# Normalising the attention context with the head dimension on partitions, turned through memory

**Profiler page.** How to read it: one execution, slowest core, us unless ns; L and a number is a source line. 1 busy time by engine, 2 the same in 40 slices (tenths; PEclk the granted TensorE clock), 3 DMA queues, 4 the chain that set the end, 5 groups by cost and what they waited for, 6 DMA issues and landing times.

```text
span 983.3 us, 26839 instructions
## 1 busy us (share of the span) xinstructions
PE 885.0 (90%) x7436; PEld 537.8 (55%) x7436; DVE 738.0 (75%) x1890; ACT 662.1 (67%) x1398; POOL 561.2 (57%) x835
## 2 busy tenths in 40 slices
PE   1378999999898899899999999999999999999983
PEld 0134554555455455466666666666666666666552
DVE  4187989899888887687788778778778778778532
ACT  0217787778767667677777777777777777776750
POOL 7656666666642434347647656656656656655454
PEclk9978999999999999899999999999999999999995
DMA  4833333333235335445546545646546546544120
GB/s 142 298 96 104 97 100 94 105 82 103 83 88 138 89 100 161 118 140 174 166 138 175 165 132 178 166 132 179 164 132 179 164 134 179 160 129 143 48 82 11
DMA packets 158708, 129.47 MB, mean 132 GB/s; under 512 B 15620, under 2 KB 142724, under 8 KB 158612
## 3 DMA queue, kind: packets, MB, share of 16 engines
q1 hardware_dynamic: 154580, 126.87, 45.5%
q10 hardware_dynamic: 4032, 1.58, 0.6%
HBM read 87.70 MB, written 40.68 MB: 131 GB/s over the span
## 4 chain that ended last, share of the span: by engine, by line
PE 71%; DVE 10%; issue 6%; ACT 5%; POOL 3%; DMA 2%; SPq 2%; ACTq 1%; DVEq 1%; POOLq 0%
PE ps_c L931 17%; PE ps_t L947 15%; PE ps_s L959 13%; PE ps_f L1054 6%; PE ps_f L1048 6%; PE ps_m L1033 3%; PE ps_p L999 3%; DVE nmax L834 3%; PE ps_p L1009 2%; ACT prob L648 2%; PE ps_m L977 2%; SPq L454 1%; DVE xn L778 1%; DVE xh L778 1%; ACT qk L709 1%
## 5 line engine op out<-in xcount | busy, mean ns | idle before, releaser
L834 DVE TENSOR_REDUCE nmax<-ps_s 128x2 f32<-128x512 f32 x768 | 513.2, 678 | 154.7 <-PE ps_s L959 149.6
L648 ACT ACTIVATE prob<-ps_t 128x512 f32<-128x512 f32 x768 | 444.9, 599 | 207.7 <-PE ps_t L947 197.7
L959 PE MATMUL ps_s<-kst,qst 96*128 96x256 bf16 x1536 | 301.8, 279 | 14.1 <-DVE nmax L834 8.7
L947 PE MATMUL ps_t<-qst,kst 100*128 100x512 bf16 x768 | 295.7, 386 | 7.1 <-ACT prob L648 5.0
L959 PEld LDWEIGHTS ps_s<-kst,qst 96*128 96x128 bf16 x1536 | 141.8, 99 | 146.2 <-DVE nmax L834 48.9
L931 PE MATMUL ps_c<-prob,vx 128*32 128x256 f32 x3072 | 207.3, 388 | 0.0
L947 PEld LDWEIGHTS ps_t<-qst,kst 100*128 100x128 bf16 x768 | 74.4, 97 | 106.6 <-issue 51.1
L931 PEld LDWEIGHTS ps_c<-prob,vx 128*32 128x32 f32 x3072 | 81.2, 109 | 69.4 <-issue 28.7
L547 POOL TENSOR_TENSOR rem<-qk,parts 128x512 f32<-128x512 f32 x48 | 55.5, 1157 | 97.7 <-ACT parts L710 97.7
L1048 PE MATMUL ps_f<-y1T,wp 128*128 128x256 f32 x256 | 68.2, 390 | 2.5 <-ACT hid L685 1.9
L723 ACT ACTIVATE csb<-ps_c 128x512 f32<-128x512 f32 x96 | 57.5, 599 | 18.3 <-PE ps_c L931 17.8
(11 more groups left out here) (131 smaller groups left out, 1140.7 us busy)
## 6 DMA issues: line engine op xcount, KB each, us to landing
parts_s<-parts SPq DMA_DIRECT2D x576, 64.0 KB, 2.1
wp<-wp_d SPq DMA_DIRECT2D x32, 579.0 KB, 3.9
qst<-parts_s SPq DMA_DIRECT2D x96, 192.0 KB, 3.6
kst<-parts_s SPq DMA_DIRECT2D x48, 384.0 KB, 4.4
rows<-row_d SPq DMA_DIRECT2D x32, 384.0 KB, 4.4
wq<-wq_d SPq DMA_DIRECT2D x32, 193.0 KB, 2.3
mod<-mod_s SPq DMA_DIRECT2D x16, 384.0 KB, 7.2
bv<-row_d SPq DMA_DIRECT2D x32, 64.0 KB, 3.2
```

Of the source, the lines that this page charges most:

```text
L648: a.activation(prob[:, c % 8], ps_t[c % 2][:], ACT.Exp, scale=SCALE).then_inc(s_exp, 1)
L834: ve.tensor_reduce(nmax[:, (m if c >= LAG else m + 1) % 2, t, 2 * r:2 * r + 2], ps_s[c % 2][:].rearrange("p (h k) -> p h k", h=2), AX.X, A ...
L947: te.matmul(ps_t[c % 2][:], kst[m][0:KROWS, r, t * P:(t + 1) * P], qst[m][0:KROWS, r].rearrange("p o s -> p (o s)"), start=True, stop=True ...
L959: last = te.matmul(ps_s[c % 2][:, o * S:(o + 1) * S], qst[i][0:MROW, r, o, t * P:(t + 1) * P], kst[i][0:MROW, r], start=True, stop=True)
```

**Starting point.**

| what | value |
|---|---|
| median of 3 runs | 983.93 us (982.86 to 986.18) |
| profiled execution, span | 983.3 us |
| TensorE busy | 885.0 us, 90% |
| VectorE busy | 738.0 us, 75% |
| ScalarE busy | 662.1 us, 67% |
| GpSimd busy | 561.2 us, 57% |
| mean granted TensorE clock | 0.973 of full speed |
| moved by DMA | 129.47 MB, 132 GB/s |

**Computes.**

```python
mod = (silu(c) @ wmod).reshape(16, 6, 1, 128)      # sa, ca, ga, sb, cb, gb
h = layernorm(x) * (1 + ca) + sa
x = x + ga * attention(h)                          # its own layer norm, softmax, out projection, residual
h = layernorm(x) * (1 + cb) + sb
x = x + gb * experts(h)

def attention_core(q, k, v):                       # the part that the change touches
    probs = softmax(q @ k.T / sqrt(8))             # per head
    ctx = probs @ v
    return ctx.reshape(B, S, 128) @ W_out.T + b_out

def experts(h):
    gate_logits = h.mean(axis=1) @ gate_w.T + gate_b
    _, top_idx = top_k(gate_logits, 2)
    # sum over the two chosen experts of softmax weight * encoder_layer(h, expert)
```

**Patch.** The sums of the softmax and the unnormalised context go to DRAM from `csb`. The sums come back as a 128x32 tile, VectorE takes their reciprocals, and these go out and come back spread over the eight lanes of each head (`rwide`). The context comes back with its 128 lanes dense in `cnT`, VectorE multiplies the two, and the out projection reads the product. The rows of the out projection's weights are put in the order of those lanes on the host. All transposes of the context, and the copy to `cnT`, are gone.

The q parts are now written in three transfers and the k parts in three, where twelve stored both. The q memory holds zeros between the heads, written once at the start, and a stacked tile is loaded whole, zeros included, in one transfer where two wrote its halves. The row of maxima is loaded in one transfer instead of two.

```diff
-SLOTS = [(0, 0), (0, 1), (0, 2), (1, 0), (1, 1), (2, 0)]
+RUNS = [(0, 3), (1, 2), (2, 1)]
+SLOTS = sum(n for _, n in RUNS)
...
 SLOTS_A = {
-    "last quad": 1, "v": 2, "context back 0": 3, "max turn": 5, "context back 1": 7, "h turn": 8,
-    "context turn": 10, "q, k": 11, "out": 12, "x turn": 12,
+    "last quad": 1, "v": 2, "max turn": 5, "h turn": 8,
+    "q, k": 11, "out": 12, "x turn": 12,
...
-    "context out": 11, "q out": 12, "k out": 13, "x out": 14,
-
-    "vx": 3, "norm": 3, "h sums": 4, "divide 0": 5, "h norm": 6, "divide 1": 8, "x sums": 10, "residual": 13,
+    "context store": 3, "q out": 12, "k out": 13, "x out": 14,
+
+    "vx": 3, "norm": 3, "h sums": 4, "reciprocals": 6, "h norm": 6, "x sums": 9, "divide": 11, "residual": 13,
 SLOTS_F = {
-    "last quad": 1, "v": 2, "context back 0": 3, "x turn": 4, "max turn": 6, "hidden 0": 7, "context back 1": 7,
-    "q, k": 8, "context turn": 11, "hidden 1": 10, "out": 13, "ffn 0": 15, "ffn 1": 15,
+    "last quad": 1, "v": 2, "x turn": 4, "max turn": 6, "hidden 0": 7,
+    "q, k": 8, "hidden 1": 10, "out": 13, "ffn 0": 15, "ffn 1": 15,
...
-    "context 0": 11, "context out": 11, "relu 1": 13, "max load": 13,
-    "last residual": 0, "last join": 3, "norm": 2, "vx": 3, "last norm": 6, "divide 0": 5, "divide 1": 7,
+    "context 0": 11, "context store": 2, "relu 1": 13, "max load": 13,
+    "last residual": 0, "last join": 3, "norm": 2, "vx": 3, "last norm": 6, "reciprocals": 5, "divide": 11,
...
 SyncE
+            def store(n, which):
+                slot = 0
+                for a, count in RUNS:
+                    if which == 0:
+                        lanes = q_s[n * QLANES + slot * HD:n * QLANES + (slot + count) * HD]
+                        sp.dma_start(lanes.rearrange("(i d) (k e s) -> (d k) i e s", d=HD, e=2, s=S)[:, :, 0],
+                                     parts[:, n, 0, a].rearrange("p s -> p () s").broadcast_to([P, count, S])).then_inc(s_store, 16)
+                    else:
+                        lanes = k_s[n, 2 * HD * slot:2 * HD * (slot + count)]
+                        sp.dma_start(lanes.rearrange("(i l) (r s) -> (l r) i s", l=2 * HD, s=S),
+                                     parts[:, n, 1, 0:count]).then_inc(s_store, 16)
+                    slot += count
+            def reciprocals_turn(w):
+                sp.wait_ge(s_rden, w + 1)
+                ge(sp, s_rwide, 16 * w)
+                sp.dma_start(den_s.rearrange("j (c n) -> (j c) n", n=VW), dens[:]).then_inc(s_rst, 16)
+                sp.wait_ge(s_cst, 64 * (w + 1))
+                ge(sp, s_op, w)
+                sp.dma_start(cnT[:], ctx_s[0:HD].rearrange("d j n -> (d j) n")).then_inc(s_cu, 16)
+                sp.wait_ge(s_rst, 16 * (w + 1))
+                wide = den_s.rearrange("j (g s) -> (j g) s", s=S)
+                sp.dma_start(rwide[:], wide.rearrange("h s -> () h s").broadcast_to([HD, NH, S])).then_inc(s_rwide, 16)
 SyncE, a step
+                if f.post == 'f':
+                    load_wp(u - 1 - UA, (m + 1) % 2, (m + 3) % RING)
                 if f.stack:
                     sp.wait_ge(s_parts, a + 1)
-                    store(a, n, 0, 4)
-                if f.post == 'f':
-                    load_wp(u - 1 - UA, (m + 1) % 2, (m + 3) % RING)
-                if f.stack:
-                    store(a, n, 4, STORES)
+                    store(n, 0)
+                    store(n, 1)
+                if f.post:
+                    reciprocals_turn(u - 1)
                 if f.ahead == 'f':
                     load_wq(u + 5 - UA, (m + 1) % 2)
...
-                    for odd in range(2):
-                        rows_o = slice(HROWS * odd, HROWS * (odd + 1))
-                        sp.dma_start(qst[i][rows_o, :, odd, :], parts_s[n, 0, rows_o]).then_inc(s_stack, 16)
-                    sp.dma_start(kst[i][0:MROW], parts_s[n, 1]).then_inc(s_stack, 16)
+                    sp.dma_start(qst[i][0:MROW].rearrange("p r o s -> p (r o s)"), wide_rows(n * QLANES, QLANES)).then_inc(s_stack, 16)
+                    sp.dma_start(kst[i][0:MROW].rearrange("p r s -> p (r s)"), k_s[n]).then_inc(s_stack, 16)
 ScalarE
+                    if due(f.post, "context store", c):
+                        act.wait_ge(s_C, 2 * w + 2)
+                        ge(act, s_rst, 16 * w)
+                        act.dma_start(dens[:], csb[HD:P:VW].rearrange("p g s -> p (g s)")).then_inc(s_dens, 16)
+                        ge(act, s_cu, 16 * w)
+                    for j in range(4):
+                        if due(f.post, "context store", c - j):
+                            act.dma_start(ctx_s[:, j], csb[VW * j:VW * j + HD + 1].rearrange("p g s -> p (g s)")).then_inc(s_cst, 16)
-                    if due(f.post, "context out", c):
-                        act.wait_ge(s_cnT, w + 1)
-                        ge(act, s_op, w)
-                        a.activation(cnT[:], ps_p[:, 0:S], ACT.Copy).then_inc(s_cnTe, 1)
 VectorE
-                    if due(f.post, "divide 0", c) or due(f.post, "divide 1", c):
-                        tile = int(due(f.post, "divide 1", c))
-                        dve.wait_ge(s_ctr, 2 * w + tile + 1)
-                        rden_done = ch.mark(ve.reciprocal(rden[:, tile], cv[:, :, HD]))
+                    if due(f.post, "reciprocals", c):
+                        dve.wait_ge(s_dens, 16 * (w + 1))
+                        ve.reciprocal(dens[:], dens[:]).then_inc(s_rden, 1)
+                    if due(f.post, "divide", c):
+                        dve.wait_ge(s_cu, 16 * (w + 1))
+                        dve.wait_ge(s_rwide, 16 * (w + 1))
+                        ve.tensor_tensor(cnT[:], cnT[:], rwide[:], ALU.mult).then_inc(s_cnTe, 1)
...
-                        ve.tensor_tensor(cn[:, tile].rearrange("p (h d) -> p h d", d=HD), cv[:, :, 0:HD],
-                                         rden[:, tile].rearrange("p h -> p h ()").broadcast_to([P, NH, HD]),
-                                         ALU.mult).then_inc(s_cn, 1)
 TensorE
-                    if due(f.post, "context back 0", c) or due(f.post, "context back 1", c):
...
-                        for g in range(QUADS):
-                            last = te.transpose(ps_p[:, g * P:(g + 1) * P], csb[:, g, t * P:(t + 1) * P], ident[:])
-                        last.then_inc(s_ctr, 1)
                     if due(f.post, "out", c):
                         pe.wait_ge(s_cnTe, w + 1)
+                        ge(pe, s_var["r"], w)
-                    if due(f.post, "context turn", c):
-                        pe.wait_ge(s_cn, 2 * w + 2)
-                        for t in range(NT):
-                            last = te.transpose(ps_p[:, t * P:(t + 1) * P], cn[:, t], ident[:])
-                        last.then_inc(s_cnT, 1)
```

More of the change, by code:

```diff
@@ L46 @@
 SCALE = float(HD) ** -0.5
-SLOTS = [(0, 0), (0, 1), (0, 2), (1, 0), (1, 1), (2, 0)]
+RUNS = [(0, 3), (1, 2), (2, 1)]
+SLOTS = sum(n for _, n in RUNS)
 PARTS = 3
-HROWS = len(SLOTS) * HD
-MROW = 2 * HROWS
+MROW = 2 * SLOTS * HD
 KROWS = MROW + 4
@@ L61 @@
 RING = 4
-STORES = 2 * len(SLOTS)
+STORES = 2 * len(RUNS)
+LANE = 2 * PAIRS * 2 * S
+SECOND = (2 * PAIRS - 1) * S
+QLANES = SLOTS * HD
 WQC = 3 * D + 2
@@ L221, in program @@
         mod_s = nc.dram_tensor("mod_s", [B, 6 * D], F32, kind="Internal").ap()
-        parts_s = nc.dram_tensor("parts_s", [2, 2, MROW, PAIRS, S], BF16, kind="Internal").ap()
-        mrow_s = nc.dram_tensor("mrow_s", [2, 2, PAIRS, S], BF16, kind="Internal").ap()
+        q_s = nc.dram_tensor("q_s", [2 * QLANES + 2, LANE], BF16, kind="Internal").ap()
+        k_s = nc.dram_tensor("k_s", [2, MROW, PAIRS * S], BF16, kind="Internal").ap()
+        ctx_s = nc.dram_tensor("ctx_s", [HD + 1, 4, QUADS * S], F32, kind="Internal").ap()
+        den_s = nc.dram_tensor("den_s", [4, QUADS * S], F32, kind="Internal").ap()
         pick_s = nc.dram_tensor("pick_s", [1, UF], U32, kind="Internal").ap()
@@ L280, in program @@
         csb = sb("csb", [P, QUADS, S])
-        rden = sb("rden", [P, NT, NH])
-        cn = sb("cn", [P, NT, D])
+        dens = sb("dens", [P, VW])
+        rwide = sb("rwide", [P, S])
         cnT = sb("cnT", [P, S])
@@ L327, in program @@
         s_const = sem("s_const")
-        s_clear = [sem(f"s_clear{i}") for i in range(2)]
+        s_ones = sem("s_ones")
+        s_cleared = sem("s_cleared")
+        s_zero = sem("s_zero")
         s_csig = sem("s_csig")
@@ L359, in program @@
         s_C = sem("s_C")
-        s_ctr = sem("s_ctr")
-        s_cn = sem("s_cn")
-        s_cnT = sem("s_cnT")
+        s_dens = sem("s_dens")
+        s_cst = sem("s_cst")
+        s_cu = sem("s_cu")
+        s_rden = sem("s_rden")
+        s_rst = sem("s_rst")
+        s_rwide = sem("s_rwide")
         s_cnTe = sem("s_cnTe")
@@ L391, in program, with wide_rows @@
         c_pool = sem("c_pool")
+        def wide_rows(lane, count):
+            return bass.AP(q_s.tensor, lane * LANE, [[LANE, count], [SECOND, 2], [1, LANE // 2]])
```

(78 more changed lines are left out.)

**Outcome.** Run time went up by 11.3%.

The change made the kernel slower: 1097.35 us median (1091.23 to 1098.64) against 984.12 us, a ratio of 1.1133 with a 95% interval of 1.1098 to 1.1167. The forecast was 928 us.

The account below looks back on a forecast made before the run. TensorE was taken to set the pace, with VectorE and waits sharing the limit in attention. From 983.9 us, 64 us saved (51 expert, 13 attention) and 8 us added back gave 928 us, range 905 to 955.

Parts of the forecast that it names:

- The padded q load doubles to about 768 KB but is needed only a unit later.: Stacked q load: twice the bytes, but needed a unit later; part of 5 to 10 us taken off for waits.
- VectorE will wait up to 1 us at the reciprocals; two stored score buffers hide part of it.: Expert step: sums issued near 701 land near 703 to 704 us; part of 5 to 10 us for waits.
- The strongest way to the other side: Both VectorE waits 2 us or more every unit, costing 2.2 us against 1.6 saved: about 1010 us; slower 0.09.
- For the 32 expert units the whole 1.6 us should show.: Expert phase: ten transposes a unit off TensorE save their full 1.6 us a unit, 51 us in all.
- 64 in its sum: Total saving from taking the transposes off TensorE: 51 us in expert units plus 13 us in attention units.
- where I counted half: The 16 attention units: VectorE and waits share the limit, so half the saving counts, 13 us.
- ScalarE issues four more transfers a unit, about 0.3 us each.: ScalarE loses the 18.3 us copy but gains four transfer issues a unit, about 0.3 us each.
- a longer drain: End of the kernel: 4 us taken off the saving for a longer drain.
- VectorE's two new groups: VectorE gets one group each of reciprocals and products a unit, estimated at 30 us, losing 49.9 us of small ones.

**Why the prediction was wrong.**

The prediction was 928 us, faster; the kernel took 1097.35 us, 11% slower than 984.12.

**The main cause.** The change puts small transfers on the path between steps and sends bulk ahead of them. In the attention and the expert phase the 32 KB load of the row of maxima goes out behind 1152 KB of stacked q and k (768 KB of it the doubled q) and took 6.46 us in one step followed; TensorE's matmuls waited 74.0 us for it and its weight loads, beside them, 50.6. In the expert phase the softmax sums go out behind 963 KB of expert weights and come back to VectorE after 4.2 to 4.4 us in two steps followed, and VectorE waited 41.7 us for them. With the q load cut back to its 384 KB of data (the narrow load) the kernel took 1036.45 us; with the expert weights left out as well, which no real kernel can do, it took 989.78 us. Together these two take away 107.6 of the 113.2 us.

**"The padded q load doubles to about 768 KB but is needed only a unit later."** This step failed. It is true of that load, but a small one queues behind it and is needed at the next unit's first scores. Issuing the row's load at slot 8 instead of 11 and 13, ahead of the bulk, took the time from 1097.35 to 1056.93 us and the idle time that this load ends from 124.6 us (TensorE's two rows together, overlapping in part) to 1.0. The padding isn't enough for it by itself. With the new q and k transfers alone, padded load and all, TensorE's two rows waited 10.9 us for the row, and the kernel took 1013.93 us; with the context's way through memory alone they waited 12.9 us. There SyncE sent q 5.2 us ahead of the row's load in an expert step; in the whole change it first waits for the reciprocals and sends their transfers, and q goes out only 2.6 us ahead. The prediction left this effect of the context's way back on SyncE's order out.

The load and the bulk come from two issuing engines, ScalarE (q10 on the page, 11.84 MB) and SyncE (q1, 159.10 MB). In the step followed the 32 KB were issued at 706.34 us; up to 711.15 us the trace has 436 packets of SyncE's queue and none of ScalarE's, and only then do the load's four packets of 8 KB move. It landed at 712.80 us, behind q (710.64) and k (711.69). The Trainium skill says, in "DMA: Bandwidth & Descriptors", section "Queues, rings and completion order", that each DMA engine takes turns between the queues it has work for, and drains a whole packet of several descriptors before it switches. By that the 32 KB should have had turns among the bulk; this trace shows them getting none for 4.8 us, and what was measured decides. Why is open: it may lie in the issue of the transfer and not in the turns.

**"VectorE will wait up to 1 us at the reciprocals; two stored score buffers hide part of it."** The mechanism was right, the term mis-sized. I took 5 to 10 us for all such waits. VectorE waited 41.7 us for the sums and 24.3 for the spread reciprocals, and once the wait for the maxima was gone the first of these grew to between 64.7 and 68.1 us: the two waits partly hide each other. The prediction had the sums back 2 to 3 us after their issue, from medians of 1.8 and 2.1 us over all transfers of their kind; right behind the weights they took over 4 us. The strongest way to the other side that the prediction named, both waits at 2 us or more in every unit, came true in part. In the kernel with the narrow load the wait for the sums was 2.0 us an expert unit (1.7 to 2.7 us in the five units between 560 and 660 us) and nothing in the attention phase; that for the spread reciprocals was 0.5 us a unit. And it cost: with the reciprocals moved from slot 5 to 8 the wait for the sums fell by 60.5 us and the time by 23.6 us, from 1036.45 to 1012.81, so over half of that wait had cost no time. That way named the context's waits only, and gave 1010 us.

**"For the 32 expert units the whole 1.6 us should show."** This step failed on its own. With six of the ten transposes left out of the kernel before, and nothing added, the busy time of their group fell by 31.5 us, all of TensorE's by 21.0 us and the time by 10.3 us (974.26 us). At that rate ten would be worth 17 us by their number, or 25 us by the 77 us of their groups' busy time, both estimates, where the prediction had 64 in its sum; by either, 928 us were out of reach even without any new wait. TensorE's row was 100.00 us busy in 100, and still 99.24 with those transposes out in the stretch from 580 to 680 us; that row didn't say how much room there was. The Trainium skill says in "Perfetto Trace Analysis", section "Identifying the Most-Contended Engine", that matmul busy time is a bad measure of how close TensorE is to its limit, and that the busy time of the weight loads is to be used with the matmul work done. The trace agrees: weight loads were 65.17 of the 100 us. In the attention phase, where I counted half, the six transposes were worth nothing (267.2 and 267.5 us).

**"ScalarE issues four more transfers a unit, about 0.3 us each."** The count is right as a net of what the row of maxima saves, and the size was too small: a unit has five new issues, and in one expert step of the kernel with the narrow load and no weights, at 615 us, they took 2.2 us of ScalarE's order (0.59, 0.54, 0.72 for two, 0.35). In that kernel TensorE waited 95.6 us for exponentials on its two rows, where it waited 46.5 before, and 51.9 with six transposes fewer and nothing else changed. That kernel has all ten transposes out, 5.7 us of waits for the sums, and an expert phase of 566.2 us against 564.9. Between 440 and 900 us the context's issues on ScalarE are 2.9% of the chain that sets its time, 13 us; the transposes that were 6.0% of it before are gone. With the five issues moved to SyncE the waits for exponentials fell to 62.8 us but the time rose to 1019.20, as the sums and reciprocals came later. So the issues on ScalarE are the likely place of the 17 to 25 us that the transposes should have given; the time that they cost isn't shown.

**What each part does alone.** The new q and k transfers alone took 1013.93 us, all but a few us of their loss in the attention phase, where ScalarE waits 26.9 us at its load of the maxima for the store ahead of it, which is itself sent right behind q and k. The context's way through memory alone took 1087.43 us, partly because there the twelve unmerged stores fill SyncE's order. Their losses, 29 and 103 us, add up to more than the 113 of the whole.

**The sum itself.** The terms against the change were 5 to 10 us for waits and 4 us for a longer drain, 9 to 14 in all, and the sum took 8. That is a slip of 1 to 6 us. The drain was about right: from the start of the last scores of `ps_t` to the end of the span it is 37.5 us before and 40.9 after. VectorE's two new groups were put at 30 us and took 38.5 (16.6 and 21.9).

**What to carry to other kernels.**

Before a result goes through memory, list what is sent ahead of it on all queues in the same step, and take its time to landing from a small transfer in that company, not from a median; then place the consumer that far behind, or send the small one first. An engine at 100% in the profile is not proof that its work sets the pace: leave some of that work out and time it before counting on the rest. When two waits end within the same step, removing one uncovers the other, so the gain of a repair is read from the time and not from the wait that went.

**What the runs showed of the hardware.**

A 16 KB transfer of sums that had 963 KB of weights sent ahead of it was back in time for VectorE only after 4.2 us (issued at 610.22 us, reciprocals at 614.45 after 1.30 us of waiting); without the weights VectorE found it ready 2.8 us after its issue (615.09 to 617.93). A load of 32 KB issued by ScalarE 2.6 us after SyncE had issued 768 KB, and 1.95 us after 384 KB more, landed after 6.46 us, and its packets moved only in the last 1.6 us of them. The same load issued ahead of the bulk was waited for 1.0 us in all. A store of 16 KB issued 1.5 us after the same 768 KB took 5.94 us, against a median of 1.8 before. The q load of twice the bytes took 6.5 us for 768 KB, where two of 192 KB had taken 3.6 us each, and the k load of unchanged size, sent behind it, went from 4.4 to 7.2 us. Leaving out six of ten transposes a unit took 21.0 us off TensorE's busy time and 10.3 us off the kernel's.
